# Eight-head attention: adding the sums of two groups of steps on VectorE, one set of ones products per half unit

**Trace summary.** The page is one execution under the profiler, slowest core; times in us unless marked ns, Lnnn a source line. Parts: engine busy times, 40 slices in busy tenths (PEclk is TensorE's granted clock), DMA queues, the critical chain, the costliest instruction groups (busy, mean ns, idle before and its releaser), DMA issues. The chain is left out here.

```text
span 2213.5 us, 28483 instructions
## 1 busy us (share of the span) xinstructions
PE 1753.0 (79%) x9410; PEld 1084.6 (49%) x9411; DVE 1126.3 (51%) x1775; ACT 804.6 (36%) x1267; POOL 675.6 (31%) x474
## 2 busy tenths in 40 slices
PE   3757799999997796886489956993898998549990
PEld 1424344444445575445357645772343443438880
DVE  5785777676774675463522244556332443650002
ACT  4255344444444354663333323552010221622220
POOL 2311757789862200000011022000221442612215
PEclk9578899999998898898699986996899999659995
DMA  3000000000000000305411114004344885975433
GB/s 118 0 1 33 1 1 1 1 1 1 1 1 1 21 1 1 65 1 220 158 34 33 31 44 179 1 16 176 133 178 158 280 292 192 380 268 156 152 109 116
DMA packets 96935, 196.70 MB, mean 89 GB/s; under 512 B 19014, under 2 KB 59168, under 8 KB 96576
## 3 DMA queue, kind: packets, MB, share of 16 engines
q1 hardware_dynamic: 68704, 121.49, 14.8%
q0 software_dynamic: 21984, 73.55, 10.8%
q10 hardware_dynamic: 6144, 0.31, 0.2%
HBM read 131.61 MB, written 63.70 MB: 88 GB/s over the span
## 5 line engine op out<-in xcount | busy, mean ns | idle before, releaser
L1376 DVE TENSOR_REDUCE peak_l0nb<-aux_ps_l0nb 128x2 f32<-128x1024 f32 x123 | 149.8, 1218 | 102.5 <-PE aux_ps_l0nb L1128 102.5
L1297 ACT ACTIVATE probs_l0nb<-st_ps_l0nb 128x1024 f32<-128x1024 f32 x128 | 124.7, 1024 | 100.5 <-PE st_ps_l0nb L1159 100.5
L2842 PE MATMUL y_ps_l_up<-w_up_l3w,xT_l_up 128*128 x312 | 144.3, 607 | 6.6 <-issue 5.2
L2842 PE MATMUL y_ps_l_gate<-w_gate_l3g,xT_l_gate 128*128 x312 | 142.2, 600 | 0.4 <-ACT xT_l_gate L2861 0.4
L2842 PE MATMUL y_ps_l_down<-w_down_l3n,xT_l_down 128*128 x624 | 141.5, 380 | 0.0
L1172 PE MATMUL out_ps_l0nb<-probs_l0nb,v_l0nb 128*64 128x512 f32 x512 | 135.2, 618 | 0.0
L2533 POOL DMA_INDIRECT xb_l_gate<-xn_scratch,tokengate_l3w x39 | 37.1, 951 | 286.6 <-issue 195.5
L2842 PEld LDWEIGHTS y_ps_l_down<-w_down_l3n,xT_l_down 128*128 128x128 f32 x624 | 116.1, 191 | 14.3
L1395 DVE TENSOR_TENSOR total_l0nb<-probs_l0nb 128x1024 f32<-128x1024 f32 x64 | 110.8, 1733 | 4.4 <-ACT probs_l0nb L1297 4.4
L2886 DVE COPY yb_l_gate<-y_ps_l_gate 128x1024 f32<-128x1024 f32 x39 | 47.7, 1224 | 104.7 <-PE y_ps_l_gate L2842 104.7
L2533 POOL DMA_INDIRECT xb_l2nb<-xn_scratch,token_l2n x23 | 22.1, 960 | 252.1 <-PE xT_ps_l2nb L2596 126.5
(11 more groups left out here) (591 smaller groups left out, 3918.3 us busy)
## 6 DMA issues: line engine op xcount, KB each, us to landing
l_y_gate<-yb_l_gate SPq DMA_DIRECT2D x39, 512.0 KB, 3.2
l_y_up<-yb_l_up SPq DMA_DIRECT2D x39, 512.0 KB, 4.7
w_l2w<-L_ffn_w_dram SPq DMA_DIRECT2D x16, 1024.0 KB, 11.8
w_gate_l3g<-L_w_gateT_dram SPq DMA_DIRECT2D x8, 1024.0 KB, 14.6
w_up_l3w<-L_w_upT_dram SPq DMA_DIRECT2D x8, 1024.0 KB, 12.5
l_inter<-w_gate_l3g SPq DMA_DIRECT2D x16, 512.0 KB
w_down_l3n<-L_w_downT_dram SPq DMA_DIRECT2D x8, 1024.0 KB, 10.5
l_y_down<-yb_l_down SPq DMA_DIRECT2D x39, 128.0 KB, 1.7
```

What stands on the lines that cost most here:

```text
L1297: nc.scalar.activation(probs[:, p % RING, :, :], st_ps[:, j, :, :], ACT.Exp, scale=DH ** -0.5)\
L1376: nc.vector.tensor_reduce(peak2[:, u % 2, r // 2, r % 2, :], row_banks(number)[0][:, :, :], AX.X, ALU.max).then_inc(aux_empty, 1)
L2842: last = nc.tensor.matmul(y_ps[:, r % 2, n * WIDE:(n + 1) * WIDE], xT[:, r % 2, c * P:(c + 1) * P], w[:, ds(e, 1), c, n * WIDE:(n + 1) * W ...
```

**Starting point.**

| | us |
|---|---|
| median of 3 runs (lowest to highest) | 2219.4 (2217.41 to 2220.18) |
| the profiled execution's own time | 2215.21 |
| its span in the trace | 2213.5 |
| busy in the span: TensorE / VectorE / ScalarE / GpSimd | 1753.0 / 1126.3 / 804.6 / 675.6 |
| the steps' stretch, 253 to 671 us: TensorE / VectorE / ScalarE / GpSimd busy | 405.5 / 296.8 / 185.9 / 316.2 |

**Task.**

```python
def _L0_ffn_ref(x, Wq, Wk, Ws, Wd, Wv, Wo):     # x: (2, 1024, 256), float32
    H, DH, E, SEL = (8, 64, 5, 2)
    scale = dh ** (-0.5)
    q = (x @ Wq).reshape(b, t, h, dh).transpose(0, 2, 1, 3)
    k = (x @ Wk).reshape(b, t, h, dh).transpose(0, 2, 1, 3)
    gl_v = (x @ Ws).reshape(b, t, h, e)
    wv = _topk_mask(gl_v, SEL) * jax.nn.sigmoid(gl_v)
    xv = jnp.einsum('btd,edk->btek', x, Wv)
    v = jnp.einsum('bthe,btek->bhtk', wv, xv)
    scores = jnp.einsum('bhid,bhjd->bhij', q * scale, k)
    probs = jax.nn.softmax(scores, axis=-1)
    attn = jnp.einsum('bhij,bhjd->bihd', probs, v)
    mask_o = _topk_mask((x @ Wd).reshape(b, t, h, e), SEL)
    return jnp.einsum('bthe,bthk,ekd->btd', mask_o, attn, Wo)
```

**Change tried.** In each half unit VectorE adds the totals of groups 0 and 1, and those of groups 2 and 3, into `total4`, and TensorE forms the ones products once, from the two tiles of `total4`. The first set of products, behind the third group, is gone. `total` has two buffers where it had four; `total4` has two.

```diff
@@ extras(g)
         if k == 0 and u > 0:
-            out.append(("sums", u - 1, 1))
+            out.append(("sums", u - 1))
...
-        if k == 2:
-            out.append(("sums", u, 0))
@@ tiles
-            total = k2.sb("total", [P, 4, 2, HALF])
+            total = k2.sb("total", [P, 2, 2, HALF])
+            total4 = k2.sb("total4", [P, 2, 2, HALF])
@@ TensorE
-                def sums(u, s):
-                    g = u * PER + 2 * s
-                    pe.wait_ge(added, g + 2)
-                    if s == 0 and u >= 1:
+                def sums(u):
+                    pe.wait_ge(added4, 2 * u + 2)
+                    if u >= 1:
                         pe.wait_ge(sums_evac, u)
                     for i in range(2):
                         for h in range(2):
                             at = (h * 2 + i) * 32
-                            last = nc.tensor.matmul(out_ps[at:at + 32, SUMS, :], S.ones[:, 0:32], total[:, (g + i) % 4, h, :],
-                                                    start=(s == 0), stop=(s == 1))
+                            last = nc.tensor.matmul(out_ps[at:at + 32, SUMS, :], S.ones[:, 0:32], total4[:, i, h, :], start=True, stop=True)
                     last.then_inc(summed, 1)
@@ ScalarE, sums(u)
-                    act.wait_ge(summed, 2 * (u + 1))
+                    act.wait_ge(summed, u + 1)
@@ VectorE
                 def add(g):
                     for p in (2 * g, 2 * g + 1):
                         emptied(dve, "scores", p)
-                    if g >= 4:
-                        dve.wait_ge(summed, (g - 4) // 2 + 1)
-                    nc.vector.tensor_tensor(total[:, g % 4, :, :], probs[:, 2 * g % RING, :, :], probs[:, (2 * g + 1) % RING, :, :],
+                    if g >= 2:
+                        dve.wait_ge(added4, (g - 2) // 2 + 1)
+                    nc.vector.tensor_tensor(total[:, g % 2, :, :], probs[:, 2 * g % RING, :, :], probs[:, (2 * g + 1) % RING, :, :],
                                             ALU.add).then_inc(added, 1)
+
+                def add_groups(q):
+                    dve.wait_ge(added, 2 * q + 2)
+                    if q >= 2:
+                        dve.wait_ge(summed, q // 2)
+                    nc.vector.tensor_tensor(total4[:, q % 2, :, :], total[:, 0, :, :], total[:, 1, :, :], ALU.add).then_inc(added4, 1)
@@ VectorE, the loop over groups
                     if rows_at(2 * g + 1) is not None:
                         rows(rows_at(2 * g + 1))
+                    if g % 2:
+                        add_groups(g // 2)
                     if k == 1 and u > 0:
                         divide(u - 1)
                     if n == 1 and k < 2 and f + 1 < F:
                         low_part(f + 1, (K, Q)[k])
```

More of the change, by code:

```diff
@@ L1065, in l0_ffn @@
             (w_in, wv_in, qk_in, logit_done, logit_evac, logit_turned, gate_set, sig_done, gx_done, gx_evac, routed, cleared, less_set,
-             one_set, slot_done, aux_done, aux_empty, hi_set, lo_set, pv, out_evac, added, summed, sums_evac, combined, inverted,
+             one_set, slot_done, aux_done, aux_empty, hi_set, lo_set, pv, out_evac, added, added4, summed, sums_evac, combined, inverted,
              v_own, v_done, y_own, y_done) = (
@@ L1069, in l0_ffn @@
                                     "gx_evac", "routed", "cleared", "less_set", "one_set", "slot_done", "aux_done", "aux_empty",
-                                    "hi_set", "lo_set", "pv", "out_evac", "added", "summed", "sums_evac", "combined", "inverted",
+                                    "hi_set", "lo_set", "pv", "out_evac", "added", "added4", "summed", "sums_evac", "combined", "inverted",
                                     "v_own", "v_done", "y_own", "y_done"))
@@ L1263, in _ @@
                     values(2 * g + 1)
-                sums(U - 1, 1)
+                sums(U - 1)
                 turn(U - 1)
@@ L1347, in _ @@
                             high_part(*which)
-                        elif kind == "sums" and which[1] == 1:
+                        elif kind == "sums":
                             sums(which[0])
```

**Effect.** Slower: a run takes 1.1% more time than it did.

| | before | changed |
|---|---|---|
| median of 4 runs each, us | 2218.4 | 2242.7 |
| lowest to highest, us | 2216.59 to 2220.18 | 2239.19 to 2246.37 |
| ratio to before, 95% interval | | 1.011 [1.009, 1.0129] |
| profiled execution's own time / span, us | 2215.21 / 2213.5 | 2239.19 / 2237.1 |

The changed kernel is 24.3 us slower, outside the range given. Nearly all of it lies in the stretch that the change touches: from VectorE's first add of `probs` tiles to the last copy of the outputs it was 669.94 - 253.05 = 416.9 us, and is now 690.21 - 250.43 = 439.8 us, 22.9 us more.

What follows compares the result with a forecast made beforehand. TensorE, at full clock, was taken to bound the stage as a whole. Long half units -8, held-up maxima +2, seven short ones +8, the last -1: +1 us, as good as no change; 2220 us, range 2208 to 2235 us.

Steps and rivals of the forecast that it cites:

- One set of ones products is 1.07 us of TensorE: TensorE, each of 16 half units: one set of eight products removed, 17 us at most off TensorE.
- The new adds cost 1.73 us each: VectorE, two more adds per half unit at the old adds' average: 3.5 us a half unit, 55 us in all.
- Long half units absorb the adds: Half units with projections: VectorE has over 13 us free; 8 x 1.0 = 8 us saved, less perhaps 2 us.
- Short half units become bound by VectorE: Half units without projections: about 25.1 us against 23.4 to 24.7, +0.4 to +1.7 us, some +8 us for seven.
- GpSimd, with 17.4 of 24.0 us of work in a short half unit and 21.4 of 26.0 us in a long one, stays within its slack: GpSimd beside the new adds, in the two stretches shown: its work should still fit, with no cost counted.
- The strongest way to the other side: New adds collide more with GpSimd; long half units keep half their saving: +19 us, 2238 us; slower by over 0.2%: 0.35.

**Why the prediction was wrong.**

The prediction was 2220 us, between 2208 and 2235, as good as no change; the changed kernel took 2242.7 us against 2218.4 us, ratio 1.011. A half unit is the work on 512 queries of two heads, in four groups of two steps; the stage has 16. Below, a long half unit is one with the projections (30.3 us before), a short one is one without (23.4 us).

**The main cause.** The two adds that the change gives VectorE in each half unit read two inputs from SBUF, as GpSimd's tensor operations of the same stage do, and the two engines run such operations in turns. An add of 1.21 us that finds GpSimd at such an operation ends 1.1 us after that operation does, and GpSimd's next one takes up to 0.9 us longer. So an added add costs not its 1.2 us but up to the rest of a GpSimd operation of 2 to 4 us besides, the row maximum behind it comes late, and TensorE, which has one PSUM tile for those scores, waits for it: 41.3 us in all after, 11.4 us before (both without one wait at the start of the stage). The number that shows it: with GpSimd's tensor work of the stage left out of both kernels, the new adds took 1214 ns instead of 1966 ns each, and the change made the kernel 17.7 us faster (2204.8 to 2187.1 us) instead of 24.3 us slower. In the stretch of the steps alone it is 12.9 us faster instead of 22.9 us slower.

The Trainium skill, in "SBUF — State Buffer", section "Who interferes with whom", says the same of this pair: a VectorE instruction with two SBUF inputs contends with a GpSimd instruction that reads SBUF, and the shared pair of ports is an exclusive lock; the section "Terms" of the same page has it held for the full instruction. The trace agrees: an add that started 0.07 us behind a GpSimd operation of 2.34 us took 3.35 us, while the maxima, which read PSUM, took 1.21 us beside the same operations.

**Step by step.**

- *One set of ones products is 1.07 us of TensorE, and TensorE bounds the stage, so the long half units keep nearly all of it.* The size was right (34.1 us of products became 17.0 us), the worth was wrong. With the set removed and no add made, the kernel gained 4.0 us, not 17: settled half units stayed at 30.35 and 23.36 us, against 30.32 and 23.38 us. TensorE came to the next group 1.0 us earlier, and the VectorE add there took 3.36 us instead of 2.33 us, since it ended when GpSimd's operation let it. TensorE's 23 busy of 24 us was read as a proof that nothing else held it. But the adds end by GpSimd's clock, the maxima stand behind the adds, and TensorE's waits for the one PSUM tile (without the one at the start) grew from 11.4 to 23.3 us.
- *The new adds cost 1.73 us each, the mean of the old ones.* They took 1.97 us, and the mean hid the place: with only the add of groups 0 and 1 made, the 16 adds took 1470 ns each, and with only the add of groups 2 and 3 made, 2462 ns.
- *Long half units absorb the adds, as VectorE has 13 us free in them.* This step failed most. The prediction counted eight half units that would save 1.0 us each, and set aside 2 us in all for a row maximum held up by the second add of the half unit before. The first of the eight stayed as long as it was, and the other seven (six long ones and the last one of this kind, which has no projections and took 22.66 us) grew by 1.8 to 1.9 us each. The free time lies later in them, under the projections; at their start VectorE does the last add of the half unit before, a maximum, the group add, a maximum and the next add without a gap, and TensorE waits 1.69 and 1.52 us there. The second group add alone costs 16.8 us over the kernel with one set and no add (2213.9 to 2230.7 us), of which 1.8 us in each settled long half unit, where the prediction had 2 us for all eight together; the first add alone costs 9.6 us (2223.5 us), nothing of it in settled long half units.
- *Short half units become bound by VectorE, +0.4 to +1.7 us.* The direction was right and the size too small. The seven together grew by 11.2 us: 2.9 to 3.0 us each in the last four, 0.2 us each in the two ahead of them, and the first became 1.0 us shorter.
- *GpSimd, with 17.4 of 24.0 us of work in a short half unit and 21.4 of 26.0 us in a long one, stays within its slack.* TensorE never waited for values that GpSimd built, so this was true as put, and it was the wrong question. What mattered was not whether GpSimd finishes in time but that it is busy 22.65 of 23.38 us in a settled short half unit, so that more than half of VectorE's adds met it: 52 entries of the timeline with over 1.35 us, of 96 adds, in the changed kernel.
- *The strongest way to the other side: the new adds collide with GpSimd, 3.5 us more in each of seven short half units, half of the saving kept in the long ones, 2238 us.* The mechanism was the right one. That the figure comes within 5 us is luck: the short half units grew by 11.2 us and not by 24.5, and the long ones lost 12.7 us and did not save 5.

The sum by half units in the two traces: the first +0.1 us, the other seven with even numbers (counted from 0) +12.7 us, the seven short ones +11.2 us, the last -1.15 us, together 22.9 us of the 24.3.

Open stays what a set of products is worth in the changed kernel: put back, it gave 2248.9 us with runs between 2240.1 and 2254.06 us. No run gave the scores a second PSUM tile, so how much of the loss goes through the single one is read from the waits alone. Leaving out GpSimd's work shows that its presence turns the gain into a loss; that turns between instructions do this, and not some other effect of it, rests on the timelines, where 51 of 52 entries with a lengthened add end 1.07 to 1.09 us behind the end of a GpSimd operation, and where adds beside a GpSimd memset of 5.22 us, which reads nothing, keep their 1.22 us.

**What to carry to other kernels.**

Before work is moved to VectorE, list which of its instructions take two inputs from SBUF and how busy GpSimd is beside them: price a new one as its least time plus the wait for a GpSimd operation already begun, not by the mean of the old ones, and look at least and largest time of a line (here 1.21 and 3.97 us) for that sign. An engine that is 97% busy may still follow another's clock: the test is whether a little work taken off it shortens the period. Free time counts only where it lies; here a wide gap stood under the projections, and the new add was put in front of it.

**What the hardware showed.**

- VectorE's adds and GpSimd's tensor operations took turns, at a cost for both: adds of 1.21 us took up to 3.97 us, and GpSimd's additions over 1280 elements took 2.88 us undisturbed and up to 3.84 us when they met an add. GpSimd's work grew from 315.3 to 328.6 us in the stretch.
- Less work on one engine lengthened another's: with a set of TensorE products removed and VectorE's program the same, VectorE's adds went from 1733 to 1894 ns on average.
- Without GpSimd's work the 64 adds of the kernel before took 1233 ns on average, and the kernel 14.7 us less.
- What GpSimd does matters, not that it is busy: two adds within its memset of 5.22 us, which only writes, took 1.22 us each, and the maxima, with their input in PSUM, took at most 1.23 us beside any GpSimd operation.
